# Attention and feed-forward kernel: the negated maximum carried in two contraction rows of the second score product, the value products issued by region of three heads

## The chip, the cores and the metric

One core of a Trainium2 chip runs the whole program. The metric is the device time in microseconds (us) from start to end of one execution; lower is better. Everything is float32; the matrix products read operands of type fp32r (a float32 word read at the fast rate of the matrix engine) or plain f32.

## The reference

x is 8 batches of 128 tokens of 512 features, ctx the same shape. What is computed, cut to what matters:

```python
def interfere(x):                       # 16 heads, 8 dims, 4 superpositions m
    return x + 0.1 * amp[0] * jnp.einsum('bhsdi,hij->bhsdj', x, interference)
qh, kh, vh = (interfere(qh), interfere(kh), interfere(vh))
scores = jnp.einsum('bhqdm,bhkdm->bhqkm', qh, kh) / math.sqrt(dk)
weights = jax.nn.softmax(scores, axis=3)           # over the keys
out = jnp.einsum('bhqkm,bhkdm->bhqdm', weights, vh)
...
x = x + attention(layernorm(x), ctx, ctx)
x = x + (silu(xn @ W_gate.T) * (xn @ W_up.T)) @ W_down.T    # xn = layernorm(x), 1376 wide
```

The softmax is exact: for every query, head and m the maximum over the 128 keys is subtracted before the exponential.

## The kernel before, in words

A full-precision product is made of three fp32r products (high by high, high by low, low by high). Attention goes through 128 heads (8 batches of 16), one head at a step g of a table that `plan` writes; the steps of batch b are g = 16b to 16b+15, and below "step 8" means g modulo 16. All engines walk the same table.

At each step PE (TensorE) does, in this order and strictly in program order:
- **A**, line 804: scores of head g, queries in the partitions, all four m side by side (512 columns), contraction over 96 rows (4 m x 3 parts x 8 dims). Its moving operand `Kbd` is a block-diagonal spread of `Kst`. VectorE reduces the result to the negated maximum `mx` (line 642).
- **jobs** of the table: projections of the next batch (`proj`, 12 products on line 774), transposes (`xT`, `stack`, `norm_out`, `oT`, `x2T`), the output product (`out`, 12 products), and `shift`, the transpose of the collected maxima `nm` (line 860). Jobs share two PSUM banks by turns, so a job also waits until the job two before it has been read.
- **B**, line 892: scores of head g-LAG_B again, now keys in the partitions, from `Kst` and the spread `Qbd`; and line 894, a second product into the same bank that adds the negated maximum: `sel` picks one head's rows of `nmbd`, 64 contraction rows. ScalarE takes the exponential into `PT` (line 550), with PTN buffers.
- **V**, line 911: head g-LAG_V times the values, four products of 32 stationary columns, one for each m, side by side in the array. Three heads (PER) share a PSUM region, six regions a batch; a column of ones in `Vpad` gives the sums.

The maxima go from VectorE (`nm`, lines 745 and 747, high and low part, every 8 heads) through the PE transpose to ScalarE, which writes `nmbd` four times with a mask (line 528). GpSimd spreads `Kst` into `Kbd` and `Qst` into `Qbd` (line 421), four heads ("a quarter") at a time, two buffers each; it may overwrite a buffer only after the last product that reads it.

`Kst` and `Qst` are made by a detour through memory: SyncE (SP) writes three pieces of the transposed projection (line 332), waits until they have landed, and reads the 96-row form back (line 344). All data DMAs of the kernel are issued by SP, in program order and on one queue. SP therefore sits in the `stack` job at its wait for `stack_written` until the write has landed:

```python
sp.wait_ge(stack_written[w], 16 * PARTS * (b + 1))
...
sp.dma_start((Kst, Qst)[w][b % ring][:, :, :]...
```

After step 127 the tail of attention runs into the feed-forward part: weights and normalised rows are loaded by SP (lines 308 to 314), and PE does gate, up and down products. Before step 0 a preparation folds the interference into the weights.

Of the kernel before, what the change touches and what calls it, by code (L numbers as in the profile page):

```python
# [4 lines left out]
F32 = mybir.dt.float32  # L5
# [17 lines left out]
LAG_B = 12  # L23
LAG_V = LAG_B + 2
HALF = H // 2
KST = 3
PTN = 3
# [8 lines left out]
def region_last(r):  # L36
# [8 lines left out]
RESULTS = dict(shift_0=9, shift_1=18,   # L45
               norm_out_0=27, norm_out_1=31, oT=33, out=34, norm2=35, x2T=38)
# [5 lines left out]
BLOCKS = dict(gate=(16, 20), up=(17, 22), split=25)  # L52

def plan():
# [17 lines left out]
    for b in range(B):  # L73
# [12 lines left out]
        place(t + RESULTS["shift_0"], "shift", b, 0)  # L86
        place(t + RESULTS["shift_1"], "shift", b, 1)
# [19 lines left out]
def build(nc, x, ctxT, Wq, Wk, Wv, WoT, bq, bk, bv, bo, mix, amp, WgT, WuT, WdT, out):  # L107
# [16 lines left out]
    with ExitStack() as ctx:  # L124
# [20 lines left out]
        Kst = [sb("Kst0", [ROWS, H, S], F32R)]  # L145
# [10 lines left out]
        Qbd = [sb(f"Qbd{i}", [ROWS, GH, M, S], F32R) for i in range(2)]  # L156
        Kst += [sb(f"Kst{i}", [ROWS, H, S], F32R) for i in range(1, KST)]
# [6 lines left out]
        selc = sb("selc", [64, HALF])  # L164
# [3 lines left out]
        mask64 = sb("mask64", [64, M])  # L168
        sel = sb("sel", [64, HALF, P], F32R)
# [15 lines left out]
        mx = sb("mx", [P, M, H])  # L185
        nm = sb("nm", [P, M, 2, HALF], F32R)
        nmbd = [sb(f"nmbd{i}", [64, M, S], F32R) for i in range(2)]
# [49 lines left out]
        x1_written = sem("x1_written")  # L237

# [47 lines left out]
        def _(sp):  # L286
# [30 lines left out]
            for g in steps:  # L317
                for j in at.get(g, []):
# [8 lines left out]
                    if j[0] == "stack":  # L327
# [16 lines left out]
                        sp.dma_start((Kst, Qst)[w][b % ring][:, :, :].rearrange("p h t -> p (h t)").bitcast(F32),  # L344
# [47 lines left out]
        def _(pool):  # L392
# [8 lines left out]
            for v in Vpad:  # L401
                for i in range(PER):

                    pool.memset(v[:, i:H:PER, :, DK * PER + i], 1.0).then_inc(pool_setup, 1)

            def spread(w, q):
# [7 lines left out]
                if (w, q) == (QW, 0):  # L414

                    ended(pool, "bias_out")
                    pool.wait_ge(wo_low, 1)
                if (w, q) == (KW, 0):
                    pool.wait_ge(dve_setup, 2)
                for m in range(M):  # L420
                    pool.tensor_scalar(bd[q % 2][:, :, m, :], st[b % ring][:, GH * u:GH * u + GH, :].bitcast(F32),  # L421
# [25 lines left out]
        def _(act):  # L447
# [29 lines left out]
            for g in steps:  # L477
                for j in at.get(g, []):
# [500 lines left out]
```

## Time and profile before

| | |
|---|---|
| median of three runs | 542.28 us (540.3 to 543.1) |
| span of the profiled execution, first to last instruction | 540.6 us |
| mean granted TensorE clock | 0.987 |
| PE busy | 509.9 us, 94% |
| VectorE busy | 278.8 us, 52% |
| GpSimd busy | 194.3 us, 36% |
| ScalarE busy | 189.1 us, 35% |

The span is 1.7 us under the median of the three runs and within their spread, so a prediction worked out against the span is given 1.7 us more. Busy time of PE counts overlapping products once and says that something is always in flight, not that the array is at its peak; the start-to-start distance of two products is the cost of the first.

### The profile page before, as it was taken

To read this page: it belongs to the slowest core of one execution; us is meant where nothing else is said; L and a number is where in the kernel's file an instruction comes from. 1 tells how busy PE (TensorE), PEld (TensorE's weight loads), DVE (VectorE), ACT (ScalarE), POOL (GpSimd) and SP (SyncE) were. 2 spreads that over 40 slices of the span, in tenths; PEclk is the share of its full clock that TensorE was granted. 3 is DMA by queue.
4 is the path that set the end of the run, shared out by engine and by line. 5 is a ranking of instruction groups with operands and counts; after the bars stand their busy time and mean duration, and the time that the engine had idled before them with its cause. 6 is when DMAs were issued, how large, how long until landed. Compare 5 with 4: busy or idle time off the path is not lost.

```text
span 540.6 us, 7992 instructions
## 1 busy us (share of the span) xinstructions
PE 509.9 (94%) x2940; PEld 348.8 (65%) x2940; DVE 278.8 (52%) x495; ACT 189.1 (35%) x405; POOL 194.3 (36%) x287
## 2 busy tenths in 40 slices
PE   4787779999999999999999999999999999999997
PEld 4774446465565565565664645478888878888885
DVE  3664824665656575666656487344454424222223
ACT  2341324534444445334345366513333311111110
POOL 3017553754846657656746585200000000000000
PEclk9898989999999999999999999999999999999999
DMA  7363633614706617426327057407525004000002
GB/s 232 138 186 87 173 101 86 175 52 136 196 21 176 157 41 202 109 78 184 91 85 209 20 161 267 118 21 255 160 72 149 32 1 149 8 0 1 1 1 78
DMA packets 65830, 59.58 MB, mean 110 GB/s; under 512 B 4896, under 2 KB 54048, under 8 KB 64256
## 3 DMA queue, kind: packets, MB, share of 16 engines
q1 hardware_dynamic: 65792, 59.07, 38.1%
q8 instruction: 24, 0.39, 0.3%
q14 instruction: 14, 0.11, 0.1%
HBM read 38.09 MB, written 20.97 MB: 109 GB/s over the span
## 4 chain that ended last, share of the span: by engine, by line
PE 83%; issue 5%; DMA 5%; DVE 3%; ACT 2%; SPq 1%; POOL 1%; POOLq 0%; ACTq 0%
PE PS L774 37%; PE PS L925 11%; PE PS L894 9%; PE PS L804 8%; PE PS L911 7%; PE PS L892 5%; DMA Qst<-stack_scratch 2%; DMA stack_scratch<-kqL 2%; PE PS L866 1%; PE PS L857 1%; PE PS L822 1%; DMA bcol<-in_bv_dram 1%; ACT reg L559 1%; DVE WL L602 1%; PE PS L874 1%
## 5 line engine op out<-in xcount | busy, mean ns | idle before, releaser
L421 POOL TENSOR_SCALAR Qbd<-Qst,mask 96x512 fp32r<-96x512 f32 x128 | 92.4, 736 | 67.5 <-PE PS L894 67.5
L642 DVE TENSOR_REDUCE mx<-PS 128x4 f32<-128x512 f32 x128 | 87.0, 688 | 41.4 <-PE PS L804 39.0
L550 ACT ACTIVATE PT<-PS 128x512 f32<-128x512 f32 x128 | 76.3, 596 | 76.8 <-PE PS L894 75.0
L421 POOL TENSOR_SCALAR Kbd<-Kst,mask 96x512 fp32r<-96x512 f32 x128 | 89.0, 710 | 30.9 <-DMA Kst<-stack_scratch 25.3
L804 PE MATMUL PS<-Kbd,Qst 96*128 96x512 f32 x128 | 63.5, 500 | 8.7 <-DMA Qst<-stack_scratch 6.1
L894 PE MATMUL PS<-nmbd,sel 64*128 64x512 f32 x128 | 63.6, 497 | 0.0
L892 PE MATMUL PS<-Qbd,Kst 96*128 96x512 f32 x128 | 55.8, 436 | 0.0
L911 PE MATMUL PS<-PT,Vpad 128*32 128x128 f32 x1024 | 54.5, 286 | 0.2 <-ACT PT L550 0.2
L894 PEld LDWEIGHTS PS<-nmbd,sel 64*128 64x128 f32 x128 | 23.5, 184 | 39.4 <-issue 39.4
L626 DVE SCALAR_TENSOR_TENSOR hu<-th,PS 128x512 f32<-128x512 f32 (+1 forms) x22 | 15.1, 686 | 62.4 <-ACT th L471 62.4
L804 PEld LDWEIGHTS PS<-Kbd,Qst 96*128 96x128 f32 x128 | 23.9, 188 | 34.7 <-issue 16.0
L911 PEld LDWEIGHTS PS<-PT,Vpad 128*32 128x32 f32 x1024 | 20.3, 108 | 31.1 <-issue 29.2
L471 ACT ACTIVATE th<-PS 128x512 f32<-128x512 f32 (+1 forms) x22 | 13.1, 597 | 68.5 <-PE PS L774 66.0
L458 ACT ACTIVATE hH<-hf 128x512 fp32r<-128x512 f32 (+1 forms) x22 | 13.9, 632 | 63.0 <-DVE hf L631 63.0
L774 PE MATMUL PS<-x2H,uH 128*128 128x512 f32 (+1 forms) x88 | 34.4, 391 | 0.0
L774 PE MATMUL PS<-x2H,gH 128*128 128x512 f32 (+1 forms) x88 | 34.4, 391 | 0.0
L774 PE MATMUL PS<-x2H,gL 128*128 128x512 f32 (+1 forms) x88 | 34.3, 390 | 0.0
L774 PE MATMUL PS<-x2L,uH 128*128 128x512 f32 (+1 forms) x88 | 34.3, 390 | 0.0
L774 PE MATMUL PS<-x2H,uL 128*128 128x512 f32 (+1 forms) x88 | 34.3, 390 | 0.0
L774 PE MATMUL PS<-x2L,gH 128*128 128x512 f32 (+1 forms) x88 | 34.3, 389 | 0.0
L925 PE MATMUL PS<-dH,hH 128*128 128x512 f32 (+1 forms) x88 | 34.3, 389 | 0.0
L925 PE MATMUL PS<-dL,hH 128*128 128x512 f32 (+1 forms) x88 | 34.3, 389 | 0.0
(111 smaller groups left out, 841.4 us busy)
## 6 DMA issues: line engine op xcount, KB each, us to landing
stack_scratch<-kqH SPq DMA_DIRECT2D x32, 256.0 KB, 2.8
Kst<-stack_scratch SPq DMA_DIRECT2D x8, 768.0 KB, 5.3
Qst<-stack_scratch SPq DMA_DIRECT2D x8, 768.0 KB, 5.8
stack_scratch<-kqL SPq DMA_DIRECT2D x16, 256.0 KB, 3.0
fin<-in_WgT_dram SPq DMA_DIRECT2D x10, 256.0 KB, 3.3
fin<-in_WuT_dram SPq DMA_DIRECT2D x10, 256.0 KB, 3.8
fin<-in_WdT_dram SPq DMA_DIRECT2D x10, 256.0 KB, 4.0
xin<-in_x_dram SPq DMA_DIRECT2D x8, 256.0 KB, 2.9
```

Source lines behind the costliest of these rows:

```text
L421: pool.tensor_scalar(bd[q % 2][:, :, m, :], st[b % ring][:, GH * u:GH * u + GH, :].bitcast(F32), mask96[:, m:m + 1], 1.0, ALU.mult, ALU.mu ...
L458: act.activation(hH[n % 2][0:mj, :], hf[0:mj, :], ACT.Copy).then_inc(hH_ready, 1)
L471: act.activation(th[0:mj, :], PS[0:mj, n % 2, :], ACT.Tanh, scale=0.5).then_inc(th_ready, 1)
L550: act.activation(PT[e % PTN][:, :, :], PS[:, 2 + e % 2, :].rearrange("p (m t) -> p m t", m=M), ACT.Exp, scale=DK ** -0.5).then_inc(exp_rea ...
L626: dve.scalar_tensor_tensor(out=hu[0:mj, :], in0=th[0:mj, :], scalar=1.0, in1=PS[0:mj, n % 2, :], op0=ALU.add, op1=ALU.mult).then_inc(hu_re ...
L642: dve.tensor_reduce(mx[:, :, h], PS[:, g % 2, :].rearrange("p (m t) -> p m t", m=M), AX.X, ALU.max, negate=True).then_inc(max_ready, 1)
L774: last = pe.matmul(out_, lhs(l, i), rhs(r, i), start=(k == 0), stop=(k == 3 * n - 1))
L804: pe.matmul(PS[:, g % 2, :], Qst[b % 2][:, h, :], Kbd[g // GH % 2][:, h % GH].rearrange("p m t -> p (m t)"), start=True, stop=True).then_i ...
L892: pe.matmul(PS[:, 2 + e % 2, :], Kst[b % KST][:, h, :], Qbd[e // GH % 2][:, h % GH].rearrange("p m t -> p (m t)"), start=True, stop=False)
L894: pe.matmul(PS[:, 2 + e % 2, :], sel[:, h % HALF, :], nmbd[e // HALF % 2][:, :, :].rearrange("p m t -> p (m t)"), start=False, stop=True). ...
L911: last = pe.matmul(PS[32 * m:32 * m + 32, 4 + rg % 2, 0:S], Vpad[b % 2][:, h, m, :], PT[v % PTN][:, m, :], start=(i == 0), stop=(h == regi ...
L925: last = pe.matmul(PS[:, 4 + t, :], a[n % 2][0:mj, t * S:t * S + S], c[j][0:mj, :], start=(j == 0 and k == 0), stop=(j == FB - 1 and k == 2))
```

## The change

The negated maxima now reach the second score product as two more contraction rows. `Kst` gets two rows of ones (rows 96 and 97, set once by GpSimd), `Qbd` two rows with the high and the low part of the negated maxima. `mx` and `nm` are laid out by head, then m; `shift` happens once every four heads instead of eight, ScalarE writes its transpose once into `nmT` (32 rows), and SP copies 16 rows of `nmT` into each of the two single rows of `Qbd` (8 KB each) by DMA. The product on line 894 is gone, with `sel`, `nmbd` and their masks. The value products of a region are issued together at the step of its last head; `PT` has six buffers. LAG_B goes from 12 to 10, and the steps of later jobs move two earlier.

```diff
-LAG_B = 12
+LAG_B = 10
-PTN = 3
+PTN = 6
-RESULTS = dict(shift_0=9, shift_1=18, 
-               norm_out_0=27, norm_out_1=31, oT=33, out=34, norm2=35, x2T=38)
+RESULTS = dict(shift=(5, 9, 13, 17),
+               norm_out_0=25, norm_out_1=29, oT=31, out=32, norm2=33, x2T=36)
-BLOCKS = dict(gate=(16, 20), up=(17, 22), split=25)
+BLOCKS = dict(gate=(14, 18), up=(15, 20), split=23)
...
             for g in steps:
+                q, first = divmod(g - LAG_B, GH)
+                q += 1
+                if first == 0 and 0 <= q < KB * B:
+
+                    ended(sp, "shift", q // KB, q % KB)
+                    since(sp, b_ready, GH * (q - 1))
+                    if q == 0:
+                        ended(sp, "bias_out")
+                        sp.wait_ge(wo_low, 1)
+                    for p in range(2):
+                        sp.dma_start(Qbd[q % 2][ROWS + p:ROWS + p + 1, :, :, :].rearrange("p h m t -> p (h m) t").bitcast(F32),
+                                     nmT[q % 2][GH * M * p:GH * M * (p + 1), :].bitcast(F32)).then_inc(nm_in[q % 2], 16)
                 for j in at.get(g, []):
...
+            pool.wait_ge(pool_setup, 11)
+            pool.memset(Kst[0][ROWS:BROWS, :, :].bitcast(F32), 1.0).then_inc(ones_set, 1)
+            pool.wait_ge(ones_set, 1)
...
-                        since(act, b_ready, HALF * (k - 1))
-                        for m in range(M):
-                            last = act.activation(nmbd[k % 2][:, m, :], ps[0:64, 0:S], ACT.Copy,
-                                                  scale=mask64[:, m:m + 1])
-                        last.then_inc(act_done, 1)
+                        since(act, b_ready, GH * (k - 2) + 1)
+                        high(nmT[k % 2][:, :], ps[0:2 * GH * M, 0:S])
...
+                        pe.wait_ge(nm_in[e // GH % 2], 32 * (e // GH // 2 + 1))
...
                     pe.matmul(PS[:, 2 + e % 2, :], Kst[b % KST][:, h, :],
-                              Qbd[e // GH % 2][:, h % GH].rearrange("p m t -> p (m t)"), start=True, stop=False)
-                    pe.matmul(PS[:, 2 + e % 2, :], sel[:, h % HALF, :],
-                              nmbd[e // HALF % 2][:, :, :].rearrange("p m t -> p (m t)"),
-                              start=False, stop=True).then_inc(b_ready, 1)
+                              Qbd[e // GH % 2][:, h % GH].rearrange("p m t -> p (m t)"),
+                              start=True, stop=True).then_inc(b_ready, 1)
...
+                b, h = divmod(g - LAG_V, H)
+                if 0 <= b < B and h in [region_last(r) for r in range(REG)]:
...
+                    for h in range(PER * r, region_last(r) + 1):
+                        v = H * b + h
+                        pe.wait_ge(exp_ready, v + 1)
+                        for m in range(M):
```

In the queue of SP, from the read of one batch's `Kst` on, before the change (kqH1 and kqL1 are the pieces of Q, the oTH and oTL rows the store of the `x2T` job):

```order
L344 DMA Kst0<-stack_scratch 96x2048 [waits kbd_built,b_ready,stack_written0]
L357 DMA x2_scratch<-oTH 512x1x128 [waits dve_done]
L357 DMA x2_scratch<-oTL 512x1x128
L332 DMA stack_scratch<-kqH1 128x4x128 [waits dve_done]
L332 DMA stack_scratch<-kqH1 128x4x128
L332 DMA stack_scratch<-kqL1 128x4x128
L344 DMA Qst1<-stack_scratch 96x2048 [waits qbd_built,a_ready,stack_written1]
L323 DMA cin<-in_ctxT_dram 128x4x128 [waits low_ctx]
```

And the same stretch of SP's queue with the change:

```order
L356 DMA Kst0<-stack_scratch 96x2048 [waits kbd_built,b_ready,stack_written0]
L369 DMA x2_scratch<-oTH 512x1x128 [waits dve_done]
L369 DMA x2_scratch<-oTL 512x1x128
L328 DMA Qbd0<-nmT0 1x16x128 [waits b_ready,act_done]
L328 DMA Qbd0<-nmT0 1x16x128
L344 DMA stack_scratch<-kqH1 128x4x128 [waits dve_done]
L344 DMA stack_scratch<-kqH1 128x4x128
L344 DMA stack_scratch<-kqL1 128x4x128
L356 DMA Qst1<-stack_scratch 96x2048 [waits qbd_built,a_ready,stack_written1]
L328 DMA Qbd1<-nmT1 1x16x128 [waits b_ready,act_done]
L328 DMA Qbd1<-nmT1 1x16x128
L328 DMA Qbd0<-nmT0 1x16x128 [waits b_ready,act_done]
```

The copies of the maxima (L328) of the quarters that B needs at steps 10 and 14 stand behind the reads of `Kst` and of `Qst`; the third, for step 2 of the next batch, behind the second.

On PE, steps 11 and 12 before the change (from the second product of one head on):

```order
L892 MATMUL PS<-Qbd,Kst 128x512 [waits dve_setup,act_done,exp_ready,qbd_built,stack_in02]
L894 MATMUL PS<-nmbd,sel 128x512
L911 MATMUL PS<-PT,Vpad 32x128 [waits exp_ready]
L911 MATMUL PS<-PT,Vpad 32x128 x3
L804 MATMUL PS<-Kbd,Qst 128x512 [waits max_ready]
```

On PE, steps 13 to 15 with the change:

```order
L897 MATMUL PS<-Qbd,Kst 128x512 [waits exp_ready]
L809 MATMUL PS<-Kbd,Qst 128x512 [waits max_ready]
L897 MATMUL PS<-Qbd,Kst 128x512 [waits exp_ready,nm_in1,qbd_built]
L914 MATMUL PS<-PT,Vpad 32x128 [waits exp_ready,reg_ready,act_done]
L914 MATMUL PS<-PT,Vpad 32x128 x3
L914 MATMUL PS<-PT,Vpad 32x128 [waits exp_ready]
L914 MATMUL PS<-PT,Vpad 32x128 x3
L914 MATMUL PS<-PT,Vpad 32x128 [waits exp_ready]
L914 MATMUL PS<-PT,Vpad 32x128 x3
L809 MATMUL PS<-Kbd,Qst 128x512 [waits max_ready]
L875 MATMUL PS<-ident,on 128x128 [waits on_ready]
```

B of step 14 now waits for the DMA semaphore `nm_in1`, three heads of values follow it in one go, and the projections of step 15 are queued behind both.

## Rows read from the trace of the kernel before

**Rows 1.** Busy time by stretch: us, busy us (instructions) of each engine, granted clock, DMA

```profile
75.90:113.20 37.30, 36.98 (x233) 21.12 (x233) 19.20 (x36) 15.82 (x38) 18.03 (x28) 0.91 0.41 107
151.10:189.00 37.90, 37.58 (x256) 22.46 (x252) 23.86 (x44) 16.63 (x40) 23.24 (x35) 1.00 0.46 126
302.80:352.70 49.90, 47.83 (x371) 24.82 (x368) 30.64 (x53) 28.92 (x66) 28.68 (x38) 1.00 0.47 148
```

**Rows 2.** Timeline of PE, one step without jobs: start us, us, instruction

```profile
151.07 0.50 PE L804 MATMUL PS<-Kbd,Qst 96*128 96x512 f32 x1
151.41 0.40 PE L892 MATMUL PS<-Qbd,Kst 96*128 96x512 f32 x1
151.73 0.49 PE L894 MATMUL PS<-nmbd,sel 64*128 64x512 f32 x1
152.16 0.43 PE L911 MATMUL PS<-PT,Vpad 128*32 128x128 f32 x8
152.51 0.50 PE L804 MATMUL PS<-Kbd,Qst 96*128 96x512 f32 x1
```

**Rows 3.** Timeline of PE: products back to back, values of two heads in one go, a transpose job

```profile
154.21 0.39 PE L774 MATMUL PS<-WL,cH 128*128 128x512 f32 x1
154.44 0.40 PE L774 MATMUL PS<-WH,cL 128*128 128x512 f32 x1
...
350.80 0.64 PE L911 MATMUL PS<-PT,Vpad 128*32 128x128 f32 x16
...
161.92 0.50 PE L804 MATMUL PS<-Kbd,Qst 96*128 96x512 f32 x1
162.26 0.60 PE L857 MATMUL PS<-ident,kq 128*128 128x128 f32 x4
```

**Rows 4.** Timeline of VectorE: from the end of the output product to norm2, and xin

```profile
160.97 0.69 DVE L724 TENSOR_TENSOR xres<-PS,xres 128x512 f32<-128x512 f32 x1 [1.54 <-PE PS L860]
163.46 0.55 DVE L730 TENSOR_SCALAR on<-xres,mv,rstd 128x512 f32<-128x512 f32 x1
...
154.73 0.98 DVE L683 TENSOR_SCALAR xin<-xin,mv,rstd 128x512 f32<-128x512 f32 x1
```

**Rows 5.** Timeline of SP's queue in one batch: issues of DMAs

```profile
164.64 0.38 SPq L332 DMA_DIRECT2D stack_scratch<-kqH  x1
...
168.79 0.33 SPq L344 DMA_DIRECT2D Kst<-stack_scratch  x1
...
172.33 0.64 SPq L357 DMA_DIRECT2D x_scratch<-oTL  x1
175.08 0.92 SPq L332 DMA_DIRECT2D stack_scratch<-kqH  x2
...
179.60 0.33 SPq L344 DMA_DIRECT2D Qst<-stack_scratch  x1
```

**Rows 6.** DMA issues of the whole run: count, KB each, median us to landing

```profile
Kst<-stack_scratch SPq DMA_DIRECT2D x8, 768.0 KB, 5.3
Qst<-stack_scratch SPq DMA_DIRECT2D x8, 768.0 KB, 5.8
...
xin<-in_x_dram SPq DMA_DIRECT2D x8, 256.0 KB, 2.9
cin<-in_ctxT_dram SPq DMA_DIRECT2D x8, 256.0 KB, 6.3
...
x_scratch<-oTL SPq DMA_DIRECT2D x8, 256.0 KB, 3.2
...
x2L<-x_scratch SPq DMA_DIRECT2D x2, 1024.0 KB, 8.1
...
mixs<-in_mix_dram SPq DMA_DIRECT2D x1, 8.0 KB, 1.9
```

**Rows 7.** The longest wait of PE in attention (timeline), and the clock after it

```profile
75.88 0.56 PE L804 MATMUL PS<-Kbd,Qst 96*128 96x512 f32 x1 [3.85 <-DMA Qst<-stack_scratch]
...
76.20:83.00 6.80, 6.80 (x23) 4.32 (x22) 2.72 (x6) 1.71 (x3) 1.01 (x2) 0.50 0.00 0
```

More of the change, by code:

```diff
@@ L22 @@
 REG = -(-H // PER)
-LAG_B = 12
+LAG_B = 10
 LAG_V = LAG_B + 2
-HALF = H // 2
+GROUPS = H // 4
+BROWS = ROWS + 2
 KST = 3
-PTN = 3
+PTN = 6
 TOK = 512
@@ L85, in plan @@
         t += H
-        place(t + RESULTS["shift_0"], "shift", b, 0)
-        place(t + RESULTS["shift_1"], "shift", b, 1)
+        for u in range(GROUPS):
+            place(t + RESULTS["shift"][u], "shift", b, u)
         place(t + RESULTS["norm_out_0"], "norm_out", b, 0)
@@ L155, in build @@
         prep.close()
-        Qbd = [sb(f"Qbd{i}", [ROWS, GH, M, S], F32R) for i in range(2)]
-        Kst += [sb(f"Kst{i}", [ROWS, H, S], F32R) for i in range(1, KST)]
+        Qbd = [sb(f"Qbd{i}", [BROWS, GH, M, S], F32R) for i in range(2)]
+        Kst += [sb(f"Kst{i}", [BROWS, H, S], F32R) for i in range(1, KST)]
         Qst += [sb("Qst1", [ROWS, H, S], F32R)]
@@ L184, in build @@
         kqL = [sb(f"kqL{w}", [P, M, S], F32R) for w in range(2)]
-        mx = sb("mx", [P, M, H])
-        nm = sb("nm", [P, M, 2, HALF], F32R)
-        nmbd = [sb(f"nmbd{i}", [64, M, S], F32R) for i in range(2)]
+        mx = sb("mx", [P, H, M])
+        nm = sb("nm", [P, 2, GH, M], F32R)
+        nmT = [sb(f"nmT{i}", [2 * GH * M, S], F32R) for i in range(2)]
         prep = ExitStack()
@@ L237, in build @@
         x1_written = sem("x1_written")
+        nm_in = [sem(f"nm_in{i}") for i in range(2)]
+        ones_set = sem("ones_set")
         pool_setup, dve_setup, mixed, wide, wo_low = [
@@ L343, in _ @@
                             sp.wait_ge(bd_built[w], M * KB * (b - ring + 1))
-                        sp.dma_start((Kst, Qst)[w][b % ring][:, :, :].rearrange("p h t -> p (h t)").bitcast(F32),
+                        sp.dma_start((Kst, Qst)[w][b % ring][0:ROWS, :, :].rearrange("p h t -> p (h t)").bitcast(F32),
                                      own.rearrange("m s d h t -> (m s d) (h t)")).then_inc(stack_in[w][b % ring], 16)
@@ L417, in spread @@
                     pool.wait_ge(wo_low, 1)
+                    pool.wait_ge(rstd_ready, 2)
+                    for k in range(1, KST):
+                        pool.memset(Kst[k][ROWS:BROWS, :, :].bitcast(F32), 1.0).then_inc(ones_set, 1)
+                    pool.wait_ge(ones_set, KST)
                 if (w, q) == (KW, 0):
@@ L909, in _ @@
-                    pe.wait_ge(exp_ready, v + 1)
-                    for m in range(M):
-                        last = pe.matmul(PS[32 * m:32 * m + 32, 4 + rg % 2, 0:S], Vpad[b % 2][:, h, m, :],
-                                         PT[v % PTN][:, m, :], start=(i == 0), stop=(h == region_last(r)),
-                                         tile_position=(0, 32 * m))
-                    last.then_inc(v_ready, 1)
+                    since(pe, reg_ready, rg - 1)
+                    for h in range(PER * r, region_last(r) + 1):
+                        v = H * b + h
+                        pe.wait_ge(exp_ready, v + 1)
+                        for m in range(M):
+                            last = pe.matmul(PS[32 * m:32 * m + 32, 4 + rg % 2, 0:S], Vpad[b % 2][:, h, m, :],
+                                             PT[v % PTN][:, m, :], start=(h % PER == 0), stop=(h == region_last(r)),
+                                             tile_position=(0, 32 * m))
+                        last.then_inc(v_ready, 1)
```

53 lines of the change are left out of this document (17 added, 36 removed).

## The prediction, made before the changed kernel ran

> **What bounds the kernel now.** I read the busy time by stretch of one batch first. Batches 2 to 6 take 37.9 us each with PE busy for 37.6, while VectorE (23.9), GpSimd (23.2) and ScalarE (16.6) have a third of the time free; batch 1 takes 37.3 at a mean granted clock of 0.91, and from step 112 to the first gate product 49.9 us pass [rows 1]. So in the steady batches only the start-to-start distances in the timeline of PE count. One step without jobs is 1.44 us: A 0.34, B 0.32, the product with `sel` 0.43, V 0.35 [rows 2]. Products that follow one of their own kind are only 0.23 apart [rows 3]. The difference sits at the changes of shape: 0.11 at A (its weight load starts with it), 0.09 at the end of B, 0.20 around `sel`, 0.13 at the end of V.
>
> **What PE saves.** Without `sel` a step costs A 0.23 + B 0.23 = 0.46. A region of three heads adds 0.09 (end of B), three times 0.22 (two heads in one go take 0.64 against 0.43 for one [rows 2, 3]), 0.13 (end of V) and 0.11 (next A): 0.99; the region of one head adds 0.55. A batch has 16 steps, five regions of three, one of one: 7.36 + 4.95 + 0.55 = 12.9 us against 16 x 1.44 = 23.0. Two more `shift` transposes cost 0.2. PE's work in a batch falls from 37.9 to 28.0. That 98 rows stream as fast as 96 is taken as certain (products of 128 rows take 0.23 too [rows 3]). VectorE and ScalarE change little: four mask copies every eight heads become one copy every four. The rows of ones are filled once by GpSimd, which idles for 14.7 of 37.9 us in a batch; without that cover the three fills would cost once at most 2.9 us each, what a spread of a quarter takes (23.2 / 8) [rows 1]. If nothing else moved, the six batches would give 59 us.
>
> **What the new wait costs.** The maxima now travel by SP, whose queue holds long waits. I follow one batch; t = 0 is A of step 0, PE at full clock.
> - Steps 0 to 7 on PE: eight steps 3.7, regions at steps 1, 4, 7 3.0, `out`, `proj_k`, `proj_q` 12 x 0.23 each 8.3, transposes of x, K, x2 0.44 each (four of 0.11) 1.3, `shift` 0.2: 16.5.
> - `out` moved to step 0, right ahead of `proj_k`, and they use the same PSUM bank; VectorE's chain after `out` (xres at 160.97, norm2 at 163.46: 2.5 us [rows 4]) then runs ahead of xin (1.0), which the transpose of x needs. `out` ends at 3.2; VectorE comes to it at about 3.9 because it does cL, `nm` and a maximum first; 3.9 + 2.5 + 0.5 (norm2) + 1.0 = 7.9, while PE is there at 6.3. This costs 1.6: stack_q (step 8) starts at 18.1, stack_k (step 3) at 10.3.
> - From A of the stack step to the first write on SP: now 2.7 (161.92 to 164.64); A is 0.11 shorter where no V precedes it, and norm2 no longer stands ahead of kqL on VectorE, so 2.4, and 2.3 for Q. From there to the read of `Kst`: 168.79 - 164.64 = 4.15 [rows 3, 5]. `Kst` is read at 16.9. The stores of x2T follow it and land, as now, 172.33 + 3.2 - 168.79 = 6.7 after that read [rows 5, 6], at 23.6; the 8 KB copies for the quarter of step 10 are issued behind them and land no earlier. PE is at B of step 10 at 20.3: **first wait, 3.4 us**.
> - Writes of Q: issued at 20.4, they need 4.5 alone (175.08 to 179.60 [rows 5]), but their data follow the stores: 23.6 + 3.3 (estimate: 4.5 less the 1.2 of issuing them) = 26.9. Then SP issues the read of `Qst`, and only then the copies for step 14.
> - Do 8 KB land at once or behind the 768 KB? No row has a small copy behind `Qst`. Alone, 8 KB took 1.9; `cin`, issued right behind `Qst`, took 6.3, where as large a load with nothing ahead took 2.9 [rows 6]. I take the latter, the nearest case: the copies land with `Qst`, 5.8 later, at 32.7. PE had come to B of step 14 at about 27: **second wait, 5 to 6 us**.
> - After it come the rest of step 14 (1.2) and step 15 (projection, transpose, A and B, 3.7): the next batch starts at 37.6.
>
> The Trainium skill, "DMA: Bandwidth & Descriptors", section on queues, rings and completion order, says that each DMA engine consumes descriptors in ring order, though a later one may finish writing first; that speaks against this change, and `cin` above agrees. The same page's anatomy of one DMA (its fit is for the gpsimd path) gives a fixed cost of about 2 us plus the bytes; by that, the copies would land at about 29.3, and the whole kernel would take some 17 us less than I say.
>
> **The clock.** After a wait of 3.85 us PE ran at 0.50 of its clock, that is 1.2 GHz, for 6.8 us [rows 7]. The second wait is longer, and what follows it (4.9 us of dense work, then `out`) is on the path. Part of the halved stretch passes inside the wait; bounds 0 and 3.4 us lost, I take 1.5, below the middle, since the clock may have come down early in the wait. After the first wait the halved stretch is covered by the second. Batch: 39.1 against 37.9.
>
> **Sum.** Batches 2 to 6 (steps 32 to 111): 5 x (+1.2) = +6. Batch 0 ends with the wait for its successor's `Qst` as before (the 3.85 above; its chain is not changed): 0. Batch 1 has no `out` and no store of x2: 37.6 less 2.8, 0.4 and 1.6 is 32.8, with 2 for the clock (some of it left from the wait before) 34.8 against 37.3: -2.5. From step 112 to the first gate product PE saves 28 heads x 0.63 = 17.6, but meets two new waits: the copy for step 122 stands behind the weights of block 2, which SP may load only after VectorE has split block 0 (about 8 us), and the copy for step 134 behind the 2 MB of x2 and the weights of block 3 (x2L alone 8.1 to landing [rows 6], about 8 us); with 2.6 for the clock: +1. The feed-forward part does not change: 0. Against the span of 540.6 this is 545.1; with the 1.7 us of the median **547 us**.
>
> **Rivals.**
> - *The copies do not queue* (2 us as for mixs), or the clock stays up. For: 8 KB are 512 bytes for each of 16 engines. Against: `cin`. Then `Qst` is read at about 26 and step 14 goes on at 28.5, a batch of 33.4 and, with half the clock loss, 34.2: 5 x (-3.7) = -18.5 - 2.5 - 2 = -23 against the median: 519. With queueing and a full clock a batch is 37.6: 5 x (-0.3) - 2.5 - 1 = -5: 537. This side decides when a batch falls under 37.5.
> - *The waits are longer.* The copies take the 6.3 us of `cin` instead of 5.8, and the clock is halved for the whole 6.8 us after the wait: 37.6 + 0.5 + 3.4 = 41.5 a batch, 5 x 3.6 = +18, with the other terms 561.
> - *The waits hardly show* (SP is not held), and GpSimd or VectorE bound: 23.3 and 24 us of work in a batch with PE at 28 and the DVE stall 1.6: 29.6 a batch, 6 x (-8) = -48, tail -8: 486. Against it stands the order of SP's queue. GpSimd's 23.2 us of spreading fit into any batch above 28, so it stays hidden under the forecast.
> - *The change doesn't do what it says*: if 98 rows cost a change of shape against 96, PE loses 2 x 0.1 a step; under the forecast this moves the first part of a batch by 1.6 us, 555.
>
> **Chances.** Forecast case (batch of 38 to 40.5 us) 0.50, of which 0.18 falls within 0.5% of before (539.6 to 545.0, about what a measurement of this kernel can tell from no change) and 0.32 above. Longer waits or a change of shape 0.17, all slower. Copies that don't queue, or a full clock, 0.28, faster. Waits that hardly show 0.05, faster. So faster 0.33, same 0.18, slower 0.49. The range leaves out the last case, the bottom of the third and the top of the second: 521 to 561; the forecast's own is 541 to 554.
>
> **What would show it.** In the trace of after: no product with `sel`; A and B 0.23 apart; PE waiting for the DMA of `nmT` at steps 10 and 14 of each batch, 3 and 5 us; copies of 8 KB landing in about 2 us for steps 2 and 6 but in 5 or more for step 14; the transpose of x waiting for VectorE; PE busy near 28 of 39 us; halved clock behind the second wait. I am wrong if a steady batch takes under 37.5 us, if the small copies land in 2 us behind `Qst`, or if PE's work in a batch is not 28.

## The result, and the profile after

The changed kernel takes 559.3 us (555.9 to 561.3) against 541.3 for the kernel before, a ratio of 1.033 (1.027 to 1.040): slower by 18 us. The forecast was 547, range 521 to 561, slower with a chance of 0.49. Ratios, here and below, leave disturbed runs out; the median of an experiment can hold some (six of eleven in experiment 1, two of four in experiment 4), so the ratio counts, and the profiled executions of experiments 1, 3, 8 and 9 are such runs.

The profiled execution has a span of 559.5 us at a mean granted clock of 0.918. Busy time by stretch of the kernel after (batch 0, batch 1, a steady batch, step 112 to the first gate product; then three stretches of halved clock, the last two inside the stretch from step 112), to be held against [rows 1]:

```profile
47.30:81.40 34.10, 25.67 (x98) 17.84 (x99) 18.21 (x32) 6.25 (x13) 22.26 (x30) 0.70 0.40 110
81.40:118.00 36.60, 28.68 (x224) 19.97 (x222) 21.25 (x41) 14.27 (x35) 22.93 (x35) 0.91 0.41 110
235.00:272.80 37.80, 30.60 (x239) 21.68 (x238) 24.20 (x48) 14.75 (x36) 22.61 (x34) 0.95 0.47 128
310.80:371.00 60.20, 38.33 (x329) 24.48 (x327) 29.62 (x56) 25.15 (x59) 23.11 (x30) 0.76 0.40 124
...
266.70:270.10 3.40, 3.40 (x32) 2.67 (x32) 0.69 (x1) 0.90 (x2) 2.24 (x4) 0.50 0.27 78
328.10:345.20 17.10, 10.76 (x74) 6.50 (x74) 6.58 (x15) 5.06 (x12) 6.07 (x10) 0.50 0.32 90
358.80:371.00 12.20, 7.08 (x67) 4.58 (x67) 1.01 (x2) 3.00 (x7) 0.00 (x0) 0.50 0.39 117
```

PE's work in this steady batch did fall, from 37.6 to 30.6 us (with 3.4 us of it at half speed), but the batch lasts as long as before. Batches 2 to 6 take 38.6, 40.1, 38.3, 37.8 and 38.0, on average 38.6 against 37.9. The 18.9 us of the spans come from batch 0 (+5.1: 29.0 before, from 46.9 to 75.9), batch 1 (-0.7), batches 2 to 6 (+3.2), the stretch behind step 112 (+10.3), and 1 us in all ahead of batch 0 and in the feed-forward part.

The timeline of PE around steps 10 and 14 of that batch (start us, us; in brackets the idle time before it):

```profile
256.80 0.40 PE L809 MATMUL PS<-Kbd,Qst 96*128 96x512 f32 x1
258.28 0.47 PE L897 MATMUL PS<-Qbd,Kst 98*128 98x512 f32 x1 [1.08 <-POOL Qbd L440]
258.68 0.86 PE L914 MATMUL PS<-PT,Vpad 128*32 128x128 f32 x24
259.47 0.50 PE L809 MATMUL PS<-Kbd,Qst 96*128 96x512 f32 x1
...
260.82 0.40 PE L897 MATMUL PS<-Qbd,Kst 98*128 98x512 f32 x1
261.05 0.39 PE L809 MATMUL PS<-Kbd,Qst 96*128 96x512 f32 x1
...
262.75 0.40 PE L809 MATMUL PS<-Kbd,Qst 96*128 96x512 f32 x1
266.27 0.47 PE L897 MATMUL PS<-Qbd,Kst 98*128 98x512 f32 x1 [3.12 <-POOL Qbd L440]
```

A follows B after 0.23 (260.82, 261.05), and values of three heads take 0.79 to the next A: the arithmetic of PE is as forecast, 98 rows cost nothing. B waits 1.1 at step 10 and 3.1 at step 14. The releaser that the rows name is wrong: GpSimd had long finished that quarter. It is the DMA of the maxima, as SP's timeline shows:

```profile
250.81 0.33 SPq L356 DMA_DIRECT2D Kst<-stack_scratch  x1
251.18 0.58 SPq L369 DMA_DIRECT2D x_scratch<-oTH  x1
251.80 0.64 SPq L369 DMA_DIRECT2D x_scratch<-oTL  x1
252.54 2.14 SPq L328 DMA_DIRECT2D Qbd<-nmT  x2
255.94 0.91 SPq L344 DMA_DIRECT2D stack_scratch<-kqH  x2
...
260.12 0.33 SPq L356 DMA_DIRECT2D Qst<-stack_scratch  x1
260.55 3.60 SPq L328 DMA_DIRECT2D Qbd<-nmT  x4
```

and the time from issue to landing of the copies of `nmT` for steps 6, 10 and 14 (of the two copies, issued at 243.2, 252.5 and 260.5):

```profile
L328 SPq DMA_DIRECT2D Qbd<-nmT x2: 509/549/589, 243.2 to 243.7; - x2
DMA to landing us min/median/max: 2.1/2.2/2.4
...
L328 SPq DMA_DIRECT2D Qbd<-nmT x2: 668/1046/1425, 252.5 to 253.3; - x2
DMA to landing us min/median/max: 4.8/5.0/5.2
...
L328 SPq DMA_DIRECT2D Qbd<-nmT x2: 509/546/582, 260.5 to 261.1; - x2
DMA to landing us min/median/max: 4.8/4.9/5.1
```

8 KB land in 2.2 us when little is under way, and in 5 when they are issued right behind a read of 768 KB (at step 10 two stores of 256 KB stand between). The second copy for step 14, issued at 261.1, lands 5.1 us later at about 266.2; B starts at 266.27. The last batch holds two waits of that kind, behind the loads of the feed-forward part:

```profile
333.45 0.76 PE L897 MATMUL PS<-Qbd,Kst 98*128 98x512 f32 x1 [7.22 <-issue]
...
362.49 0.77 PE L897 MATMUL PS<-Qbd,Kst 98*128 98x512 f32 x1 [7.14 <-DMA Qbd<-nmT]
```

Ahead of the first of them SP issued the copy only at 329.22, behind the weights (326.35 on), and it landed within 3.5 us. Batch 0 holds a wait of 4.4 us at step 10 (B at 71.31, right after the copies behind the read of `Kst`).

### The profile page after: what moved, and what is told of

Read it like the earlier page. It is cut to its first block, busy times and chain, and to the rows that moved or that the text cites. A ratio compares the mean times of both kernels' runs of the same rounds, so it can differ in the third digit from the quotient of the medians.

```text
span 559.5 us, 7902 instructions
## 1 busy us (share of the span) xinstructions
PE 465.7 (83%) x2828; PEld 349.9 (63%) x2828; DVE 283.1 (51%) x524; ACT 174.5 (31%) x373; POOL 195.9 (35%) x290
## 4 chain that ended last, share of the span: by engine, by line
PE 57%; POOL 15%; issue 14%; DVE 6%; DMA 4%; ACT 3%; SPq 1%; POOLq 0%; ACTq 0%
PE PS L779 33%; PE PS L927 11%; POOL Qbd L440 8%; POOL Kbd L440 6%; PE PS L914 4%; PE PS L897 3%; PE PS L809 3%; DVE mx L648 1%; DVE nm L752 1%; DMA Qst<-stack_scratch 1%; PE PS L827 1%; DMA stack_scratch<-kqL 1%; DMA bcol<-in_bv_dram 1%; DMA Qbd<-nmT 1%; PE PS L875 1%
## 5 line engine op out<-in xcount | busy, mean ns | idle before, releaser
L648 DVE TENSOR_REDUCE mx<-PS 128x4 f32<-128x512 f32 x128 | 85.2, 683 | 55.9 <-PE PS L809 55.0
L440 POOL TENSOR_SCALAR Qbd<-Qst,mask 96x512 fp32r<-96x512 f32 x128 | 88.7, 710 | 46.1 <-PE PS L897 46.0
L897 PE MATMUL PS<-Qbd,Kst 98*128 98x512 f32 x128 | 62.1, 488 | 45.5 <-POOL Qbd L440 23.8
L809 PE MATMUL PS<-Kbd,Qst 96*128 96x512 f32 x128 | 61.5, 488 | 4.8 <-DMA Qst<-stack_scratch 2.7
L897 PEld LDWEIGHTS PS<-Qbd,Kst 98*128 98x128 f32 x128 | 26.8, 210 | 57.3 <-issue 31.5
L914 PE MATMUL PS<-PT,Vpad 128*32 128x128 f32 x1024 | 45.5, 318 | 0.0
L914 PEld LDWEIGHTS PS<-PT,Vpad 128*32 128x32 f32 x1024 | 29.7, 125 | 16.0 <-issue 15.0
L809 PEld LDWEIGHTS PS<-Kbd,Qst 96*128 96x128 f32 x128 | 26.6, 209 | 21.0 <-issue 11.3
L779 PE MATMUL PS<-WH,cH 128*128 128x512 f32 x64 | 30.6, 478 | 4.8 <-DVE xres L729 2.4
L927 PE MATMUL PS<-dH,hL 128*128 128x512 f32 (+1 forms) x88 | 34.2, 389 | 0.0
```

Source lines behind the costliest of these rows:

```text
L440: pool.tensor_scalar(bd[q % 2][0:ROWS, :, m, :], st[b % ring][0:ROWS, GH * u:GH * u + GH, :].bitcast(F32), mask96[:, m:m + 1], 1.0, ALU.mu ...
L648: dve.tensor_reduce(mx[:, h, :], PS[:, g % 2, :].rearrange("p (m t) -> p m t", m=M), AX.X, ALU.max, negate=True).then_inc(max_ready, 1)
L779: last = pe.matmul(out_, lhs(l, i), rhs(r, i), start=(k == 0), stop=(k == 3 * n - 1))
L809: pe.matmul(PS[:, g % 2, :], Qst[b % 2][:, h, :], Kbd[g // GH % 2][:, h % GH].rearrange("p m t -> p (m t)"), start=True, stop=True).then_i ...
L897: pe.matmul(PS[:, 2 + e % 2, :], Kst[b % KST][:, h, :], Qbd[e // GH % 2][:, h % GH].rearrange("p m t -> p (m t)"), start=True, stop=True). ...
L914: last = pe.matmul(PS[32 * m:32 * m + 32, 4 + rg % 2, 0:S], Vpad[b % 2][:, h, m, :], PT[v % PTN][:, m, :], start=(h % PER == 0), stop=(h = ...
```

## The experiments

Theory: the loss comes from copies of the maxima that stand behind large transfers in SP's program and behind their bytes, and from the halved clock after PE's waits. Rivals: other engines (VectorE's chain after `out`, GpSimd), the grouping of V, or a DMA cost that no order avoids. Times below are the ratio times the median of before measured with it; these medians lie between 539.0 and 541.3 us, so a difference between two experiments can be off by some 2 us, and the ratios are the safer thing to compare.

**1. Grouping alone.** The kernel before with only the value products by region:

```diff
-PTN = 3
+PTN = 5
-        kqH = [sb(f"kqH{w}", [P, M, S], F32R) for w in range(2)]
-        kqL = [sb(f"kqL{w}", [P, M, S], F32R) for w in range(2)]
+        kqH = [sb("kqH0", [P, M, S], F32R), xTH]
+        kqL = [sb("kqL0", [P, M, S], F32R), xTL]
...
                     if j[0] == "xT":
                         multiplied(act, *j)
+                        since(act, stack_written[QW], 16 * PARTS * b)
...
+                if 0 <= b < B and h in [region_last(r) for r in range(REG)]:
...
+                    for h in range(PER * r, region_last(r) + 1):
```

> The kernel before with the value products by region alone (PT has five buffers; the pieces of Q share xTH and xTL to make room for them). Theory 1 (the grouping saves changes of shape on PE and costs nothing): steps without a region take A 0.34 + B 0.32 + the product with sel 0.43 = 1.09 us, a region adds about 0.22 for each head and one change; against 1.44 a step that is some 0.13 us times the 10 heads that no longer stand alone, plus what a V of its own costs in the next A, 1.5 to 2.5 us a batch, 12 to 20 us in all: 522 to 530. Rival (the grouping costs: exponents wait for their PT buffer, the region copies on ScalarE come in a burst): 541 or more.

Measured: ratio 0.992 (0.989 to 0.996), 536.4. A steady batch is 37.3 (before 37.9). Neither: it gains, but a fifth to a third of what the theory said. Steps of 1.09 without V and of 1.88 with a region of three came as expected, 4.06 for three heads against 4.32; but the product with `sel` keeps A and B apart, so a region saves 0.26 and a batch at most 1.3, of which 0.6 shows. The whole profiled execution, of 542.3 us, can't be added up from this: its last stretch took 57.8 us against 49.9, with PE at half clock for 20.4 of them, though the waits right before the clock fell were 0.6 us and less. Why is open.

**2. Rows alone.** The changed kernel with value products head by head, as before.

```diff
-                if 0 <= b < B and h in [region_last(r) for r in range(REG)]:
...
+                v = g - LAG_V
+                if 0 <= v < B * H:
```

> The changed kernel with the value products issued head by head as before. Theory 1 (the batch ends by the chain through SP, not by PE's work): PE's work rises by about 3 us a batch, most of it inside the waits at steps 10 and 14, so these shrink by that and the time stays within 5 us of 559, or falls a little since shorter waits bring less halved clock. Rival (PE's work is the bound and grouping is the part that gains): +18 us, 577.

Measured: ratio 1.058 (1.053 to 1.063), 571.7: 12 to 13 us slower than the changed kernel. A miss for both numbers. A batch is 40.7, 2.1 more than 38.6. The theory had put all added work of PE inside the waits. In the steps, A of step 0 to A of step 8 (where the chain of Q starts) takes 1.0 more, steps 8 to 14 take 1.2 less (the wait at step 10 is gone), and from step 14 on 2.3 more: B of step 14 now waits 4.4, and the clock is halved for 6.8 us behind it:

```profile
231.81 0.76 PE L897 MATMUL PS<-Qbd,Kst 98*128 98x512 f32 x1 [4.40 <-POOL Qbd L440]
```

So work ahead of the Q step lengthens the chain through SP one for one; only work between the Q step and B of step 14 is covered.

**3. The copies on ScalarE's queue.** The same copies at the same steps, issued by ScalarE:

```diff
         @block.sync
...
-                if first == 0 and 0 <= q < KB * B:
-                    ended(sp, "shift", q // KB, q % KB)
...
         @block.scalar
...
+                if first == 0 and 0 <= q < KB * B:
+                    ended(act, "shift", q // KB, q % KB)
+                    since(act, b_ready, GH * (q - 1))
...
+                    for p in range(2):
+                        act.dma_start(Qbd[q % 2][ROWS + p:ROWS + p + 1, :, :, :].rearrange("p h m t -> p (h m) t").bitcast(F32),
+                                     nmT[q % 2][GH * M * p:GH * M * (p + 1), :].bitcast(F32)).then_inc(nm_in[q % 2], 16)
```

> The changed kernel with the copies of nmT issued on ScalarE's queue at the same steps instead of SP's. Theory 1 (they are late because they stand behind the reads of Kst and Qst, in SP's program order and in its queue): they land in 2 to 3 us, the waits at steps 10 and 14 (1.1 and 3.1 us) and the one at step 10 of batch 0 (5.9 us) go, and with them most of the halved clock: a batch of 33 to 35 us, in all 515 to 530. Rival 1 (the 768 KB of a read fill the DMA engines, whatever queue the copies are on): landings of 4 us and more at step 14, time near 555. Rival 2 (VectorE's chain after out and GpSimd's spreads take over): waits gone, batch of 36 or more, 540 to 550.

Measured: ratio 0.947 (0.941 to 0.953), 511.6, a little below what the theory gave. From the timelines of SP's and ScalarE's queues:

```profile
228.38 0.33 SPq L344 DMA_DIRECT2D Kst<-stack_scratch  x1
...
229.60 0.51 ACTq L495 DMA_DIRECT2D Qbd<-nmT  x1
...
230.14 0.74 ACTq L495 DMA_DIRECT2D Qbd<-nmT  x1
...
234.76 1.23 ACTq L495 DMA_DIRECT2D Qbd<-nmT  x2
...
237.88 0.33 SPq L344 DMA_DIRECT2D Qst<-stack_scratch  x1
```

their landings (step 10, then step 14):

```profile
L495 ACTq DMA_DIRECT2D Qbd<-nmT x2: 510/624/738, 229.6 to 230.1; - x2
DMA to landing us min/median/max: 5.2/5.3/5.3
...
L495 ACTq DMA_DIRECT2D Qbd<-nmT x2: 510/599/688, 234.8 to 235.3; - x2
DMA to landing us min/median/max: 2.6/2.7/2.7
```

and two batches of the run by stretch:

```profile
142.90:179.80 36.90, 33.20 (x239) 23.08 (x239) 24.46 (x48) 14.78 (x36) 23.18 (x36) 0.86 0.46 131
179.80:212.40 32.60, 28.79 (x239) 20.55 (x238) 24.01 (x48) 14.79 (x35) 20.23 (x31) 1.00 0.55 148
```

The theory holds for step 14 and rival 1 for step 10. The copies for step 14 are no longer held by SP's wait for the writes of Q: they go 3.1 us ahead of the read of `Qst`, and that wait is gone. Those for step 10 are issued 1.2 us behind the read of `Kst` (and 0.3 us or more behind the two stores of the `x2T` job), from another queue, and still take 5.3, as on SP's. So do those for step 2 of the next batch, issued at 240.4 and 240.9 behind the reads of `Qst` (237.88) and `cin` (238.73) on SP's queue: 4.6 to 5.7. Batch 0 is 30.2 instead of 34.1.

The Trainium skill, "DMA: Bandwidth & Descriptors", section on queues, rings and completion order, says that a DMA engine takes turns, packet by packet, between the queue rows that it has work for, but also that the increment of the semaphore lands only after every earlier write from that engine, across its queues.
**4. The clock.** The changed kernel with products that nobody reads ahead of B of steps 10 and 14:

```diff
+                    since(pe, exp_ready, e - 1)
+                    if g >= H and g % H in (10, 14):
+                        for _ in range(30 if g in (122, 134) else (4, 13)[g % H == 14]):
+                            pe.matmul(PS[:, 2 + e % 2, :], Qst[max(0, min(g, B * H - 1)) // H % 2][:, h, :],
+                                      Kbd[min(g, B * H - 1) // GH % 2][:, 0].rearrange("p m t -> p (m t)"),
+                                      start=True, stop=True)
                     if h % GH == 0:
                         pe.wait_ge(bd_built[QW], M * (e // GH + 1))
```

> The changed kernel with products that nobody reads (Qst by Kbd, into the bank that B is about to overwrite) ahead of B in the waits: 4 at step 10, 13 at step 14 of each batch from batch 1 on, 30 in the waits at steps 122 and 134. They change no wait for a DMA. Theory 1 (a part of the loss is the halved clock that follows a wait of PE): the granted clock stays near 1 behind these waits, a steady batch falls from 38.6 to about 37, the stretch from step 112 to the first gate product from 60.2 to about 55: 545 to 550. Rival (the clock falls from something else than idle PE, or its loss lies inside the waits): the time stays at 559 or rises by the extra products.

Measured: ratio 1.015 (1.007 to 1.022), 548.3, some 10 us less than the changed kernel (ratio 1.033), with the median landing of the copies as before (3.7 us, against 3.8); the ratio rests on two executions. One batch:

```profile
185.00:222.20 37.20, 32.99 (x257) 23.75 (x256) 24.17 (x48) 14.84 (x36) 22.54 (x34) 1.00 0.46 130
```

Batches 2 to 6 take 36.9 on average, where the changed kernel takes 38.6, and this one shows a clock of 1.00: the halved clock costs some 1.6 us a batch. In the last stretch 30 products were too many: 63.2 instead of 60.2.

**5. The copies ahead of the reads, all on SP.**

```diff
+            held = []
+            def read_stack(w, b):
...
                                      nmT[q % 2][GH * M * p:GH * M * (p + 1), :].bitcast(F32)).then_inc(nm_in[q % 2], 16)
+                    while held:
+                        read_stack(*held.pop(0))
...
                     if j[0] == "stack":
...
-                        sp.wait_ge(stack_written[w], 16 * PARTS * (b + 1))
...
+                        if b == 0 or (b, w) == (1, QW):
+                            read_stack(w, b)
+                        else:
+                            held.append((w, b))
```

> The changed kernel, all copies still on SP, but SP issues the reads of Kst and Qst only after the next copies of nmT (from batch 1 on; the Q of batch 1 as before). Theory 1, as the run on ScalarE's queue left it (what a copy waits for is SP's program order and the bytes that were issued before it, whatever the queue): the copies for step 14 now stand behind the writes of Q alone and land in some 3 us instead of 5, as on ScalarE's queue; those for step 10 lose the read of Kst ahead of them but keep the store of x2T: both waits shrink to under 1 us, a steady batch falls from 38.6 to 33 to 35 us, in all 525 to 540. Rival (it is SP's own queue that is slow, order in it aside): landings stay at 5 us, 555 or more.

Measured: ratio 0.976 (0.968 to 0.984), 527.8. Landings for steps 10 and 14:

```profile
L345 SPq DMA_DIRECT2D Qbd<-nmT x2: 569/580/590, 161.0 to 161.6; - x2
DMA to landing us min/median/max: 1.8/1.8/1.9
...
L345 SPq DMA_DIRECT2D Qbd<-nmT x2: 755/802/849, 166.8 to 167.6; - x2
DMA to landing us min/median/max: 2.5/2.7/3.0
```

Both waits are gone, on SP's own queue: the order decides, not the queue. Behind the three writes of Q, as many bytes as a read, the copies took only 2.5 to 3.0: in the changed kernel these writes land 2.6 to 3.2 us after their issue, the reads of `Kst` and `Qst` 5.5 and 5.6. A batch is 33.7, in the forecast of the theory. The two waits of the last batch stay (7.4 and 7.0). A new one shows at step 1 (7.2 to 8.6 us instead of 5.5), from the timeline of VectorE:

```profile
145.42 0.69 DVE L619 TENSOR_TENSOR cL<-cin,cH 128x512 fp32r<-128x512 f32 x1 [4.12 <-ACT cH L480]
```

The read of `Qst` is later, `cin` is issued behind it, and VectorE, in order, stands at cL while `out` is done; `proj_k` waits 1.6 for the bank that VectorE must empty.

**6. The loads of the last batch.**

```diff
-        place(WEIGHTS["load"], "ffw_load", j)
+        place(WEIGHTS["load"] + 4 * (j == 2), "ffw_load", j)
-    place(t + 1, "x2_load", 0)
-    place(t + 1, "ffw_load", EARLY)
+    place(t + 3, "x2_load", 0)
+    place(t + 3, "ffw_load", EARLY)
```

> The changed kernel with three loads moved in SP's order in the last batch: the weights of block 2 from step 115 to 119 (behind the copy for step 122), x2 and the weights of block 3 from step 129 to 131 (behind the copy for step 134). Theory 1 (the two waits of 7.2 and 7.1 us in the last batch come from these loads ahead of the copies): both fall under 3 us, the stretch from step 112 to the first gate product from 60.2 to 48 to 52, in all 549 to 552. Rival (moving the loads moves the wait to the gate products or the splits): 556 or more.

Measured: ratio 1.008 (1.004 to 1.012), 545.0, 14 us less than the changed kernel, and a gain 4 us larger than expected. By stretch, from step 112 to the first gate product:

```profile
307.50:352.70 45.20, 35.87 (x328) 23.22 (x327) 30.42 (x56) 25.22 (x59) 24.08 (x30) 0.85 0.53 165
```

45.2 instead of 60.2: the two waits of 7.2 and 7.1 are gone, and the gate products don't wait. PE runs at half clock for 13.7 us of it (from 328.3 and from 341.9), against 29.3 in the changed kernel.

**7. `out` two steps later,** on the kernel of experiment 3:

```diff
-               norm_out_0=25, norm_out_1=29, oT=31, out=32, norm2=33, x2T=36)
+               norm_out_0=25, norm_out_1=29, oT=31, out=34, norm2=35, x2T=38)
```

> The changed kernel with the copies on ScalarE's queue, and out, norm2 and x2T back at steps 34, 35 and 38 (two steps after proj_k's start instead of right ahead of it). Theory 1 (out ahead of proj_k holds the transposes of x by VectorE's chain, 0.8 to 1.6 us a batch, and the store of x2T now comes after the copies of step 10): a batch gains 1 to 2 us on the 512.3 of the kernel without this edit: 502 to 507. Rival (the chain of VectorE is hidden, or the waits only move to later transposes): 510 or more.

Measured: ratio 1.002 (0.998 to 1.007), 542.0: 30 us slower than the kernel of experiment 3. Against the theory, and more than the rival gave a reason for. The wait at step 10 is gone (that step takes 1.36 us), but step 1 takes 9.4 to 10.8 in batches 3 to 6, against 5.5 to 6.2. PE and VectorE in their timelines:

```profile
187.26 0.37 PE L865 MATMUL PS<-ident,nm 128*32 128x128 f32 x1 [3.25 <-DVE nm L752]
...
186.13 0.69 DVE L608 TENSOR_TENSOR cL<-cin,cH 128x512 fp32r<-128x512 f32 x1 [4.45 <-ACT cH L457]
186.74 0.17 DVE L750 CAST nm<-mx 128x16 fp32r<-128x16 f32 x1
```

`cin` was issued at 178.16 and landed 7.3 us later. With `out` at step 0, PE had 2.8 us of work while it landed; without, the `shift` of step 1 waits, since `nm` stands behind cL on VectorE. A second wait (1.8 at step 5) has the chain after `out` ahead of `nm`. So the place of `out` covered a late load, and what I had named as its cost is small beside that. This is read from the rows; a run with `out` late and `cin` early, which would test it, was not made.

**8. Holding `Kst` and the store until the copies have landed,** copies on ScalarE's queue, with the loads of experiment 6:

```diff
+                if first == 0 and 0 <= q < KB * B and held:
+                    sp.wait_ge(nm_in[q % 2], 32 * (q // 2 + 1))
+                    while held:
+                        job = held.pop(0)
+                        job[0](*job[1:])
```

> Copies on ScalarE's queue, the loads of the last batch moved as above, and the read of Kst and the store of x2T issued by SP only when the copies for step 10 have landed. Theory 1 (bytes already in flight delay a small copy on any queue): copies for step 10 land in 2 to 3 us instead of 5.3, the wait of 1.1 to 1.9 us there goes and with it the halved clock of half of the batches: batches 32 us, last stretch shorter by 5: 490 to 502. Rival (Kst now comes too late for GpSimd's spreads, or the clock falls all the same): 508 or more.

Measured: ratio 0.968 (0.960 to 0.978), 523.5, slower than experiment 3 and not the 490 to 502 of the theory; the rival has the number. From the waits of PE in batches 3 and 4:

```profile
PE PS L831 <- DMA Qst<-stack_scratch: 4.5, 2, 3.6
```

The wait at step 10 went (the step takes 1.35 us), but SP read `Kst` only at 241.27, the store and the writes of Q queued behind it, and `Qst` was read at 250.40: the delay came out as a wait for `Qst` ahead of step 0 of the next batch. A held transfer must still be early.

**9. `cin` early,** on the kernel of experiment 3:

```diff
-                    if j[0] == "split_ctx" and b:
+                    if j[0] == "split_ctx" and b == 1:
...
                         sp.dma_start(xin[:, :], x[b + 1]).then_inc(x_in, 16)
+                        if b:
+                            sp.wait_ge(low_ctx, b + 1)
+                            sp.dma_start(cin[:, :, :], ctxT[b + 1].rearrange("(k p) t -> p k t", p=P)
+                                         ).then_inc(c_in, 16)
```

> The changed kernel with the copies on ScalarE's queue, and from batch 1 on the load of the next context (cin) issued next to the load of xin, 14 steps earlier, instead of behind the read of Qst. The run with out two steps later was 29 us slower because VectorE stood at cL, waiting for cin (7.3 us from issue to landing behind Qst), with nm behind it. Theory 1 (cin's landing is a second chain through the queue that bounds step 1): with out where the change put it this gives back the 0.8 us at proj_k and up to 0.7 at step 1, so 0.5 to 1.5 us a batch: 503 to 510; the wait at step 10 stays. Rival (cin moves the bytes into the way of the writes of K and of the copies for step 10): 512 or more.

Measured: ratio 0.944 (0.937 to 0.950), 508.5, as the theory said; its interval overlaps that of experiment 3, so the gain of 2 to 3 us is not shown by itself. The waits at step 10 stay.

**10. The edits of 5, 6 and 9 together,** all copies on SP, of which the lines that set the order are:

```diff
+                    while held:
+                        read_stack(*held.pop(0))
...
+        place(WEIGHTS["load"] + 4 * (j == 2), "ffw_load", j)
...
+                    if j[0] == "split_ctx" and b == 1:
```

> All copies on SP; reads of Kst and Qst behind the copies of nmT, the three loads of the last batch moved, and cin loaded early. Theory 1 (SP's order is the whole cause of the loss): the waits at steps 10 and 14 and the two of the last batch are gone together, step 1 takes 5.5 us instead of 7.2 to 8.6, a batch is 31.7 to 32.5 us and the clock stays full: 495 to 508. Rival (gains overlap, the last batch waits elsewhere): 512 or more.

Measured: ratio 0.932 (0.928 to 0.935), 502.2: the fastest, 37 us under the kernel before and, by the ratios, some 55 under the changed one. By stretch (a steady batch, the last stretch) and the waits of PE in that batch:

```profile
201.60:233.90 32.30, 28.63 (x240) 20.59 (x240) 25.13 (x48) 14.53 (x36) 23.03 (x35) 1.00 0.55 150
...
266.20:312.40 46.20, 37.34 (x328) 23.94 (x328) 31.92 (x58) 25.10 (x59) 24.71 (x33) 0.82 0.52 162
```

```profile
PE PS L794 <- DVE xres L744: 1.2, 1, 1.2
PE PS L886 <- DVE kqL L623: 1.0, 1, 1.0
PE PS L794 <- DVE oTL L623: 0.8, 1, 0.8
PE PS L886 <- ACT reg L589: 0.7, 1, 0.7
```

No wait for a copy is left in a steady batch, and PE's 28.6 us are close to the 28.0 of the forecast. The 3.7 us that remain above it are waits for VectorE and ScalarE.

**11. The same with value products head by head,** as in experiment 2:

```diff
-                if 0 <= b < B and h in [region_last(r) for r in range(REG)]:
...
+                v = g - LAG_V
+                if 0 <= v < B * H:
```

> The kernel with all copies on SP and the moved loads, but value products head by head as before the change. Theory 1 (without waits PE's own time counts, and grouping three heads saves 1.0 us a region, from steps of 1.03 against 0.47 + 0.57 + 1.01): +4 to +6 us a batch, some +30 to +40 on the kernel with grouped values. Rival (transposes and projections hide it, as in the kernel before, where grouping gave 0.6 us a batch): +5 to +10.

Measured: ratio 0.942 (0.938 to 0.946), 507.7.

```profile
207.30:240.60 33.30, 31.59 (x242) 19.61 (x238) 25.01 (x48) 15.21 (x37) 22.91 (x35) 1.00 0.52 145
```

The rival: 5.5 us. Grouping takes 3.0 us of PE's work out of a batch (31.6 to 28.6), but the waits for VectorE and ScalarE give 2.0 back.

**12. The early `cin` and the moved loads in the kernel before:**

```diff
-                    if j[0] == "split_ctx" and b:
+                    if j[0] == "split_ctx" and b == 1:
...
-    place(t + 1, "x2_load", 0)
+    place(t + 3, "x2_load", 0)
```

> The kernel before, with the product by sel and single value products, but with the loads of cin, of the weights of block 2, of x2 and of the weights of block 3 where the kernel of 503 us has them. Theory 1 (before the change PE's work is the bound, and no load is late): steady batches stay at 37.9, the last stretch at 49.9, 537 to 541, so the order of the loads is worth something only with the new rows. Rival (a part of the 36 us by which that kernel beats the one before comes from the loads alone): 530 or less.

Measured: ratio 0.996 (0.993 to 0.999), 538.6, batches 37.9 and a last stretch of 49.9 as before. So the new order is worth 2 us without the rows; with single value products in both, the rows are worth some 29 to 31 (ratios 0.996 and 0.942; 538.6 to 507.7), where the kernel of experiment 11 also holds the reads back behind the copies and has its later jobs two steps earlier.

## Why the prediction was right, and where it was not

It gave the sign and, for the steady batches, the mechanism. The time is 12 us above the forecast: inside the range, but above the forecast case's own 541 to 554. Against the forecast's span of 545.1 the 14.4 us missing are batch 0 (+5.1), batch 1 (+1.8), batches 2 to 6 (-2.8), the last stretch (+9.3) and the two ends (+1), so a part of the misses cancelled.

- **PE's work, 28.0 a batch:** 28.6 measured in experiment 10, where the clock is 1.00. A and B 0.23 apart, V of three 0.79, 98 rows as fast as 96: as forecast.
- **Copies behind `Qst` land with it (5.8):** 4.8 to 5.1. The two ends of the estimate, 2 and 6.3 us, were both right for some copy: 2.2 with little under way, 5 behind a read of 768 KB. What I had put down to one queue holds across queues for step 10 (experiment 3), and what held step 14 was SP's program order.
- **First wait 3.4:** 1.1. `Kst`'s read, the stores and the copies came nearly as worked out (copies landed 23.1 after A of step 0, against 23.6), but PE was at step 10 2 us later than forecast, because its waits were 2.3 instead of 1.6 (kqL 1.0, oTL 0.8, xres 0.5) and its work in steps 0 to 7 took 17.3 instead of 16.5. The wait that made up the 1.6, the transpose of x for VectorE, did not come: PE begins that transpose at 242.10 without a wait.
- **Second wait 5 to 6:** 3.1, for PE came 1.1 later and the copies 1.5 earlier (31.2).
- **Clock 1.5 a batch:** experiment 4 gives 1.6, net of what the waits cover. In batches 2 to 6 of the changed kernel PE was busy at half clock for 25.9 us, which is 2.6 a batch lost.
- **Batch 39.1:** 38.6 on average; batches 2 to 6 +3.2 instead of +6, batch 1 -0.7 instead of -2.5.
- **Batch 0: 0** is the first step that failed. "Its chain is not changed" looked only at the wait for `Qst` at its end. The copies for step 10 stand behind the read of the next `Kst` there too: a wait of 4.4 with halved clock behind it, +5.1. The executions of experiments 4 and 6, whose batch 0 is the same program, took 31.9 and 32.0 for it, so some 2 of the 5.1 vary from one to the next with the clock; experiments 3 and 10 took 30.2: on ScalarE's queue the copies still travel with `Kst`, with a wait of 1.9, and in experiment 10 they are ahead of it.
- **Last stretch +1** is the second: +10.3. Its terms were -17.6 for PE's work, 16 for the two waits and 2.6 for the clock. The waits were 14.3 (7.2 and 7.1), and the work was right: PE was busy for 38.3 us there, 17.8 of them at half clock (10.76 and 7.08 in the two stretches at 0.50), which is 29.4 us at full clock against 47.8 before, 18.4 less. What was mis-sized is the clock, 8.9 us (half of the 17.8) instead of 2.6, and what was left out are the waits for ScalarE and VectorE that come up when PE gets faster: PE is idle for 21.9 us instead of 2.1, so 5.5 more than the two waits explain. With both waits gone (experiment 6) the stretch is 45.2, 4.7 less than before: 17.9 less work at full clock, 6.0 for the clock, 7.2 more idle.
- **The rivals:** the one nearest in number, longer waits at 561, is not what happened: it has steady batches of 41.5, and they took 38.6. That 98 rows cost a change of shape is ruled out by the 0.23. Copies that do not queue (519) is near to experiments 3 and 5, at 512 and 528. "Waits that hardly show", 29.6 a batch and 486 in all, is too low: with no such wait left a batch is 32.3 and the kernel 502, for the stalls that grouped values bring (experiment 11) were not in it.

Not settled: how experiment 2's 2.3 us behind step 14 divide into the longer wait and the clock; and why the profiled run of experiment 3 shows a halved clock in some batches only (2, 3 and 6, at 37 us each, against 33 in 4 and 5), the instructions being the same.

## What to carry to other kernels

A small result that moves from an engine onto a DMA gets its latency from the transfers issued just before it; here that held on both queues used. Put the big transfers behind it in the issuing order, and look at the first and the last batch as at the steady one. A step of PE is worth what it saves only where PE is the last to arrive: sum the saving per stretch against the idle time of that stretch, count on the waits for other engines coming up, and price the halved clock behind each new wait. Before moving a job away, look at which late load it covers.

## What the hardware showed that was not expected

A copy of 8 KB from ScalarE's queue, issued 1.2 us behind a read of 768 KB on SP's (with two stores of 256 KB between), took 5.3 us, about the same as on SP's own queue (4.8 to 5.2), against 1.8 when it was issued ahead of that read (experiment 5). Products that nobody reads, put into PE's waits, made the changed kernel some 10 us faster (experiment 4). And the same batch of instructions took 32.6 us at a granted clock of 1.00 and 36.9 at 0.86 within one execution (experiment 3): PE's idle time is alike in both (3.7 and 3.8 us), so the 4.3 us between them are the clock. Nor did the clock fall behind long waits alone: in the profiled execution of experiment 1 PE ran at 0.50 for 20.4 us after waits of 0.6 us and less.
